# A two-layer graph network on eight cores: the first layer norm's mean moved from the data into the second layer's weights

## The chip, the cores and the metric

One Trainium2 chip, all 8 cores, one launch. The metric is the device time in microseconds of the slowest core. The cores do not talk to each other; each computes 512 of the 4096 rows of the result.

## The reference

```python
# x: 4096 x 128 f32; adj: 4096 x 4096 int32 (few ones per row, and the diagonal)
a = (adj == 1)
agg = (a @ x) / a.sum(axis=1, keepdims=True)
x1 = layernorm(x + agg @ W0.T + b0)              # first layer, no gain or bias
Wh = x1 @ W1
f1, f2 = Wh @ a1, Wh @ a2
e = leaky_relu(f1[:, None] + f2[None, :], 0.2)   # only where adj > 0
h = elu(softmax(e, axis=1) @ Wh)
out = layernorm(x1 + h)                          # layernorm: (v - mean) / sqrt(var + 1e-5)
```

## The kernel before

**Own part.** Each core first works on its own 512 rows. SyncE loads x (transposed) and the core's columns of the adjacency in eight groups (`OWN_ORDER`, line 58) through five slots. TensorE projects x with W0 (L679), ScalarE and VectorE split the result into two fp16 halves (L528, L971), VectorE turns the adjacency into 0/1 (L978), and TensorE sums it against the halves (L690) into four PSUM banks, one for each tile of 128 own rows. Meanwhile the core finds which other nodes its rows reach and builds a list of them (L1029, L712).

**Rounds.** The listed nodes (12 records of 128 nodes here) need their own first-layer rows too. GpSimd gathers each record with two indirect transfers (L440: own adjacency columns, x and half of the node's adjacency row; L451: the other half) into five slots; a slot is filled again once its record is consumed. Record k belongs to tile c = 4 + k; tiles 0 to 3 are the own rows. In round r every engine does its share in program order, which is written out by hand in `round_of` of each engine:

- VectorE: `binary(r)` (L1119, L1122, L1128: record r to 0/1, each half after its transfer), in round 3 the four `f1_diag` operations (L1192), then `scores` (L1167), then `chain_sums(c)` for the tiles of `sums_of(r)`: 0 and 1 in round 0, 2 and 3 in round 1, 4 and 5 in round 2, then one a round.
- TensorE: `turn` (L773, transposes of the 0/1 words), `attend` (L847), `aggregate` (L781, 32 products), with `chain_turn(c)` (L752) and `chain_project(c)` (L758) of the tiles of `chains_of(r)` set between its groups of eight products.
- ScalarE: `excess` (L593), `front` (L576, the transposed words back to SBUF), `chain_project(c)` (L557 to L568).
- GpSimd: adds the bias to the record's x (L491), `chain(c)` (L459: rstd as (var + eps) to the power -0.5), then the gather of record r + 5. In round 0 it comes to `chain(0)` only after `first_gathers`, that is the gathers of records 0 to 4.

**The chain of one tile.** In `chain_sums(c)` (from L1080) VectorE makes y = x + agg + b (L1098), its statistics (L1100, L1102), the variance plus eps (L1106), and then subtracts the mean from y in place (L1108), which increments `mean_free`. TensorE's `chain_turn(c)` waits for `mean_free`, transposes y; ScalarE copies it to `x1t` (L557); TensorE multiplies it with `w1_sb`, whose 131 columns are W1, W1 a1, W1 a2 and 0.2 W1 a2 (L758); ScalarE scales the product by rstd into exponents, f2, f1 and `whs` (L561 to L566). For own tiles it also scales y itself into `x1_own` (L565), which the end needs for x1 + h (L1235). y has four slots: tile c + 4 may overwrite y only when tile c is turned and, for own tiles, copied to `x1_own`.

**End.** After round 11 come three rounds without a record, in which tile 15 runs through its chain and the last scores are attended, and then the normalisation (L1216 to L1257, GpSimd L504 and L506, ScalarE L635).

## Time and profile before

| | us |
|---|---|
| median of 3 runs | 153.07 (153.02 to 154.55) |
| the profiled execution, its own time | 153.07 |
| its span, slowest core (core 5) | 151.3 |
| the other cores' spans | 144.8 to 150.8 |
| TensorE busy, core 5 | 112.6 (74%) |
| VectorE busy, core 5 | 117.5 (78%) |
| ScalarE busy, core 5 | 64.7 (43%) |
| GpSimd busy, core 5 | 66.0 (44%) |

The span is the time from a core's first instruction to its last; the execution's own time has 1.8 us more around it. Busy shares are means over stages with different limits. Times in the rows further down are counted from the start of the span of the core that is named, and an L number is a line of the kernel before.

### The profile page before, as it was taken

The page shows a single profiled execution, that of the slowest core. Times are in us where ns is not written, and L with a number is a line of the kernel's source. Part 1 is how long each engine was busy: PE and PEld are TensorE (multiplying, and loading weights), DVE is VectorE, ACT ScalarE, POOL GpSimd, SP SyncE. Part 2 cuts the span into 40 slices and gives each one's busy share as a digit, 9 for nine tenths or more (in the row PEclk, how much of TensorE's full clock was granted, in tenths as well). Part 3 has the DMA queues.
Part 4 walks back from the last instruction along what each step waited for, and adds up shares of the span by engine and source line. Part 5 has one row for each costly group of instructions (what it writes and reads, how often), then busy time and mean ns, then how long its engine had stood idle before and what let it go on. Part 6 is the DMA issues. An engine that isn't in the chain of part 4 may idle for free.

```text
span 151.3 us, 2750 instructions; the slowest of 8 cores (144.8 to 151.3 us)
## 1 busy us (share of the span) xinstructions
PE 112.6 (74%) x903; PEld 98.8 (65%) x903; DVE 117.5 (78%) x305; ACT 64.7 (43%) x187; POOL 66.0 (44%) x69
## 2 busy tenths in 40 slices
PE   0091189896595499979199499999999997899800
PEld 0191188884385367867188489999998996678700
DVE  0757777989798999787683399998987967467792
ACT  3000755597700112466313754728264362653511
POOL 0300000404740889889757048988708345011011
PEclk9997558999999758999856999999999999999985
DMA  4799989999899999999999999999999600000002
GB/s 66 276 310 325 287 178 336 339 338 355 259 326 326 319 357 334 333 312 342 319 363 330 344 331 321 340 340 341 323 336 324 264 11 0 0 4 0 0 0 69
DMA packets 6213, 38.14 MB, mean 252 GB/s; under 512 B 953, under 2 KB 1593, under 8 KB 2483
## 3 DMA queue, kind: packets, MB, share of 16 engines
q0 software_dynamic: 3600, 26.62, 52.5%
q1 hardware_dynamic: 2160, 10.82, 22.1%
q10 hardware_dynamic: 432, 0.46, 1.6%
q8 instruction: 9, 0.15, 0.4%
q14 instruction: 12, 0.10, 0.2%
HBM read 40.11 MB, written 0.26 MB: 267 GB/s over the span
## 4 chain that ended last, share of the span: by engine, by line
PE 43%; DMA 33%; ACT 6%; issue 5%; DVE 5%; SPq 3%; POOL 2%; POOLq 0%; ACTq 0%
PE ps L781 23%; DMA arena<-own_t 21%; DMA arena<-rec_rest,index 12%; PE ps L847 8%; PE ps L773 4%; ACT a L539 3%; PE ps L758 2%; PE ps L690 2%; SPq L378 2%; PE ps L871 1%; PE ps L712 1%; ACT weights L593 1%; PE ps L752 1%; DVE x_own_sb L1192 1%; POOL arena L440 1%
## 5 line engine op out<-in xcount | busy, mean ns | idle before, releaser
L781 PE MATMUL ps<-xparts,a01t 128*128 128x257 f16 x384 | 52.5, 289 | 2.5 <-ACT a01t L576 2.2
L781 PEld LDWEIGHTS ps<-xparts,a01t 128*128 128x128 fp8e5 x384 | 39.5, 104 | 10.1 <-issue 2.2
L459 POOL TENSOR_TENSOR rstd<-vare,minus_half 128x1 f32<-128x1 f32 x16 | 21.7, 1413 | 30.5 <-DVE vare L1106 30.5
L576 ACT ACTIVATE a01t<-ps 128x512 f32<-128x512 f32 x22 | 12.6, 598 | 27.3 <-PE ps L773 27.1
L539 ACT ACTIVATE a<-arena 128x512 int8<-128x512 int32 x21 | 13.0, 618 | 18.1 <-DMA arena<-own_t 18.1
L773 PE MATMUL ps<-ident,a 128*128 128x128 f32 x96 | 14.3, 282 | 7.5 <-DVE a L1128 4.4
L679 PE MATMUL ps<-w0t_sb,arena 128*128 128x128 f32 x64 | 11.2, 347 | 11.5 <-DMA arena<-xt 7.2
L679 PEld LDWEIGHTS ps<-w0t_sb,arena 128*128 128x128 f32 x64 | 10.4, 255 | 11.6 <-issue 11.1
L773 PEld LDWEIGHTS ps<-ident,a 128*128 128x128 f32 x96 | 11.2, 144 | 8.6 <-DVE a L1128 5.1
L690 PE MATMUL ps<-xparts,own 128*128 128x257 f16 x128 | 15.6, 277 | 1.2 <-DVE own L978 1.2
L690 PEld LDWEIGHTS ps<-xparts,own 128*128 128x128 fp8e5 x128 | 12.5, 99 | 3.6 <-DVE own L978 1.8
L1167 DVE SCALAR_TENSOR_TENSOR weights<-weights,e2s,mask 128x512 f32<-128x512 f32 (+1 forms) x11 | 7.8, 727 | 5.9 <-ACT weights L593 5.8
L426 POOL TENSOR_TENSOR x_own_sb<-x_own_sb,b_rows 128x512 f32<-128x512 f32 x1 | 1.7, 1683 | 23.5 <-DMA x_own_sb<-x_own 23.5
L847 PE MATMUL ps<-whs,weights 128*128 128x129 f32 x96 | 11.9, 275 | 0.0
L593 ACT ACTIVATE weights<-e_rows,e2s 128x512 f32<-128x512 f32 (+1 forms) x15 | 11.5, 801 | 0.2
L847 PEld LDWEIGHTS ps<-whs,weights 128*128 128x128 f32 x96 | 11.3, 191 | 0.0
L440 POOL DMA_INDIRECT arena<-rec_first,index x6 | 7.8, 1296 | 6.9 <-issue 6.9
L1128 DVE TENSOR_SCALAR a<-arena 128x2048 fp8e5<-128x2048 int32 x6 | 7.3, 1222 | 3.8 <-DMA arena<-rec_rest,index 3.8
L557 ACT ACTIVATE x1t<-ps 128x128 f32<-128x128 f32 x16 | 4.4, 278 | 13.2 <-PE ps L752 13.2
L561 ACT ACTIVATE e2s<-ps,rstd 128x2 f32<-128x2 f32 x16 | 4.2, 263 | 13.6 <-PE ps L758 13.6
L978 DVE TENSOR_SCALAR own<-arena 128x2048 int8<-128x2048 int32 x8 | 9.8, 1219 | 0.0
L451 POOL DMA_INDIRECT arena<-rec_rest,index x6 | 9.0, 1497 | 1.6 <-issue 1.6
(136 smaller groups left out, 205.6 us busy)
## 6 DMA issues: line engine op xcount, KB each, us to landing
arena<-own_t SPq DMA_DIRECT2D x8, 1024.0 KB, 16.9
arena<-xt SPq DMA_DIRECT2D x4, 512.0 KB, 7.7
x_own_sb<-x_own ACTq DMA_DIRECT2D x1, 256.0 KB, 15.3
w_all_sb<-w_all SPq DMA_DIRECT2D x1, 129.0 KB, 9.1
out<-arena SPq DMA_DIRECT2D x1, 128.0 KB, 1.8
out<-arena ACTq DMA_DIRECT2D x1, 128.0 KB, 2.0
arena<-rec_first,index POOLq DMA_INDIRECT x6, 18.1
arena<-rec_rest,index POOLq DMA_INDIRECT x6, 19.9
```

Of the source, the lines that this page charges most:

```text
L440: pool.indirect_dma_start(rec_in(k)[:, 0:REC_FIRST], None, rec_first[:, :], where, **bound).then_inc(rec_landed[s], 16)
L451: pool.indirect_dma_start(rec_in(k)[:, REC_FIRST:REC], None, rec_rest[:, :], where, **bound).then_inc(rest_landed[s], 16)
L459: nc.gpsimd.tensor_tensor(rstd[:, c % OT:c % OT + 1], vare[:, c % OT:c % OT + 1], minus_half[:, 0:1], ALU.pow).then_inc(rstd_ready, 1)
L539: nc.scalar.activation(junk[:, b], own_in[:, i % IN_SLOTS, b], ACT.Relu, accum_out=reach[:, (q - 1) * NB + b:(q - 1) * NB + b + 1]).then_i ...
L576: nc.scalar.activation(a01t[:, k % 2, half * N // 8:(half + 1) * N // 8].bitcast(F32), ps[:, 2 + half, :], ACT.Copy).then_inc(copied, 1)
L593: nc.scalar.activation(weight[:, c % 2, cols], e1_rows[:, cols], ACT.Relu, bias=e2a_minus[:, c:c + 1], scale=e2[:, c:c + 1]).then_inc(weig ...
L679: mm = nc.tensor.matmul(ps[:, XW_BANK + q % XW_BANKS, b * F:(b + 1) * F], xt_sb[:, (q * NB + b) * P:(q * NB + b + 1) * P], w0t_sb[:], star ...
L690: mm = nc.tensor.matmul(ps[:, OWN_BANKS[c], 0:XW], own01[:, q * NB + b, c * P:(c + 1) * P].bitcast(F8), xparts[:, q * NB + b, :], start=(i ...
L773: mm = nc.tensor.transpose(ps[:, 3 if piece == 1 else 2, n * P:(n + 1) * P], words[:, j * P:(j + 1) * P], ident[:])
L781: mm = nc.tensor.matmul(ps[:, 4 + k % 2, 0:XW], a01t_tiles[:, k % 2, q, :, b], xparts[:, q * NB + b, :], start=(q == 0 and b == 0), stop=( ...
L847: mm = nc.tensor.matmul(att_ps(t), prob_of(c)[:, t * P:(t + 1) * P], whs[:, c, :], start=(c == first and t % ATT == 0), stop=(c == last), ...
L978: nc.vector.tensor_scalar(own01[:, q * NB:(q + 1) * NB, :].rearrange("p b i -> p (b i)"), own_in[:, i % IN_SLOTS].rearrange("p b i -> p (b ...
```

## The change

The subtraction of the mean (L1108) goes. Instead the mean is taken out of `w1_sb` once: TensorE sums the 128 rows of `w1_sb` with a matrix of ones (every row of the product holds the column sums), and VectorE subtracts a 128th of it (`centre_weights`, behind `own_binary(0)`). Since the centred columns sum to zero, y times them equals (y - mean) times the old ones. `chain_turn` now waits for `y_ready` (L1098). ScalarE no longer makes `x1_own`; VectorE does, with one operation for each own tile, (y - mean) times rstd (`own_rows`), in rounds 1 and 2 ahead of that round's sums. y_ready is incremented by L1098, rstd_ready by GpSimd's L459.

```diff
@@ ScalarE, chain_project
                 if c < OT:
                     nc.scalar.activation(f1[:, c:c + 1], wh_ps[:, F:F + 1], ACT.Copy, scale=this)
-                    nc.scalar.activation(x1_own[:, c], y[:, c], ACT.Copy, scale=this).then_inc(x1_own_ready, 1)
@@ TensorE, own_part
                 pe.wait_ge(w1_ready, 1)
+                nc.tensor.matmul(w1_sums_ps, ones[:], w1_sb, start=True, stop=True).then_inc(w1_summed, 1)
@@ TensorE, chain_turn
-                pe.wait_ge(mean_free, c + 1)
+                pe.wait_ge(y_ready, c + 1)
@@ TensorE, chain_project
                 if c >= 1:
                     pe.wait_ge(wh_copied, c)
+                else:
+                    pe.wait_ge(w1_centred, 1)
@@ VectorE
+            def centre_weights():
+
+                dve.wait_ge(w1_summed, 1)
+                nc.vector.scalar_tensor_tensor(w1_sb, w1_sums_ps, -1.0 / F, w1_sb, ALU.mult, ALU.add).then_inc(
+                    w1_centred, 1)
@@ VectorE, own_part
                     own_binary(i)
+                    if i == 0:
+                        centre_weights()
@@ VectorE, chain_sums
                 if c >= OT:
                     dve.wait_ge(y_turned, c - OT + 1)
-                    dve.wait_ge(x1_own_ready, min(c - OT + 1, OT))
...
-                nc.vector.tensor_scalar(y[:, c % OT], y[:, c % OT], moments[:, c % OT, 0:1], None,
-                                        ALU.subtract).then_inc(mean_free, 1)
+
+            def own_rows(c):
+
+                dve.wait_ge(rstd_ready, c + 1)
+                nc.vector.tensor_scalar(x1_own[:, c], y[:, c], moments[:, c, 0:1], rstd[:, c:c + 1], ALU.subtract,
+                                        ALU.mult).then_inc(x1_own_ready, 1)
@@ VectorE, round_of
+                for c in sums_of(r - 1) if 0 < r < 3 else []:
+                    own_rows(c)
                 for c in there(sums_of(r), count):
                     chain_sums(c)
@@ VectorE, finish
+                dve.wait_ge(x1_own_ready, OT)
```

VectorE's queue at the end of round 1's `binary` and the start of tile 2's sums, before:

```order
L1119 TENSOR_SCALAR a<-early_rec 128x2048 [waits rec_landed1]
L1122 TENSOR_SCALAR mask<-early_rec,valid 128x512
L1128 TENSOR_SCALAR a<-early_rec 128x2048 [waits rest_landed1]
L1090 RECIPROCAL inv_deg<-ps 128x1 [waits xb_own_ready,own_summed]
L1091 TENSOR_REDUCE agg<-ps 128x128
L1093 TENSOR_SCALAR rdeg<-inv_deg,xw_unscale 128x1 [waits inverted]
L1098 SCALAR_TENSOR_TENSOR y<-agg,rdeg,x_own_sb 128x128 [waits summed]
```

The same place in the changed kernel (lines 1132 to 1107 are 1119 to 1098 of before, L1121 is `own_rows`):

```order
L1132 TENSOR_SCALAR a<-early_rec 128x2048 [waits rec_landed1]
L1135 TENSOR_SCALAR mask<-early_rec,valid 128x512
L1141 TENSOR_SCALAR a<-early_rec 128x2048 [waits rest_landed1]
L1121 TENSOR_SCALAR x_own<-y,moments,rstd 128x128 [waits rstd_ready] x2
L1100 RECIPROCAL inv_deg<-ps 128x1 [waits xb_own_ready,own_summed]
L1101 TENSOR_REDUCE agg<-ps 128x128
L1103 TENSOR_SCALAR rdeg<-inv_deg,xw_unscale 128x1 [waits inverted]
L1107 SCALAR_TENSOR_TENSOR y<-agg,rdeg,x_own_sb 128x128 [waits summed]
```

Two instructions that wait for GpSimd's rstd now stand between the record and the sums.

TensorE's queue around the last tile's turn, behind round 11, before:

```order
L847 MATMUL ps<-whs,weights 128x129 [waits prob_ready]
L847 MATMUL ps<-whs,weights 128x129 x3
L752 MATMUL ps<-ident,y 128x128 [waits x1t_copied,mean_free]
L758 MATMUL ps<-w_all_sb,x1t 128x131 [waits wh_copied,x1t_copied]
L847 MATMUL ps<-whs,weights 128x129 [waits prob_ready]
```

The same place in the changed kernel:

```order
L849 MATMUL ps<-whs,weights 128x129 [waits prob_ready]
L849 MATMUL ps<-whs,weights 128x129 x3
L752 MATMUL ps<-ident,y 128x128 [waits x1t_copied,y_ready]
L760 MATMUL ps<-w_all_sb,x1t 128x131 [waits wh_copied,x1t_copied]
L849 MATMUL ps<-whs,weights 128x129 [waits prob_ready]
```

No instruction moved here; only the semaphore that the turn waits for is another. The trace shows each of these f32 products as two passes, so the four products of L847 ahead of the turn are eight in its rows.

## Rows read from the trace of the kernel before

**Rows 1.** Spans of three cores: length from first to last instruction, mean granted TensorE clock.

```profile
core 0: 146.6 us, clock 0.938
core 1: 150.8 us, clock 0.911
...
core 5: 151.3 us, clock 0.905
```

**Rows 2.** Chain of waits, core 5: start (us), length (us), what ran or was waited for.

```profile
54.21 18.84 DMA arena<-rec_rest,index
...
75.65 2.07 PE ps L871 x8
...
86.79 1.06 PE ps L781 x8
...
127.11 0.45 PE ps L773 x4
...
138.17 0.89 PE ps L847 x8
```

**Rows 3.** Chain of waits, core 1.

```profile
73.03 27.76 DMA arena<-rec_rest,index
```

**Rows 4.** Timeline, core 5, VectorE: start, length, instruction, [idle before it <- who ended it].

```profile
55.31 0.28 DVE L1108 TENSOR_SCALAR y<-y,moments 128x128 f32<-128x128 f32 x1
55.51 1.22 DVE L1119 TENSOR_SCALAR a<-early_rec 128x2048 fp8e5<-128x2048 int32 x1
...
58.17 0.16 DVE L1090 RECIPROCAL inv_deg<-ps 128x1 f32<-128x1 f32 x1
...
64.63 1.23 DVE L1128 TENSOR_SCALAR a<-arena 128x2048 fp8e5<-128x2048 int32 x1 [1.07 <-DMA arena<-rec_rest,index]
...
73.08 1.23 DVE L1128 TENSOR_SCALAR a<-arena 128x2048 fp8e5<-128x2048 int32 x1 [1.68 <-DMA arena<-rec_rest,index]
...
88.80 1.22 DVE L1119 TENSOR_SCALAR a<-early_rec 128x2048 fp8e5<-128x2048 int32 x1
```

**Rows 5.** Timeline, core 1, VectorE.

```profile
93.01 1.59 DVE L1128 TENSOR_SCALAR a<-early_rec 128x2048 fp8e5<-128x2048 int32 x1 [1.95 <-DMA early_rec<-rec_rest,index]
```

**Rows 6.** Timeline, core 5, all engines, the last chain.

```profile
137.62 0.35 DVE L1098 SCALAR_TENSOR_TENSOR y<-agg,rdeg,xb 128x128 f32<-128x128 f32 x1
...
138.01 1.05 PE L847 MATMUL ps<-whs,weights 128*128 128x129 f32 x8
...
138.62 0.28 DVE L1108 TENSOR_SCALAR y<-y,moments 128x128 f32<-128x128 f32 x1
...
138.96 0.33 PE L752 MATMUL ps<-ident,y 128*128 128x128 f32 x1
```

**Rows 7.** Instructions on tile y, core 5: duration in ns as minimum/median/maximum, first and last start.

```profile
L565 ACT ACTIVATE x_own<-y,rstd x4: 405/406/408, 62.9 to 71.4; 128x128 f32<-128x128 f32 x4
```

**Rows 8.** Timeline, core 5, GpSimd.

```profile
57.11 1.95 POOL L451 DMA_INDIRECT arena<-rec_rest,index  x1 [0.27 <-issue]
...
59.50 1.10 POOL L459 TENSOR_TENSOR rstd<-vare,minus_half 128x1 f32<-128x1 f32 x2
...
88.77 1.68 POOL L459 TENSOR_TENSOR rstd<-vare,minus_half 128x1 f32<-128x1 f32 x1 [6.19 <-DVE vare L1106]
```

**Rows 9.** Timeline, core 0, VectorE.

```profile
71.16 0.86 DVE L1192 TENSOR_SCALAR x_own_sb<-ident,f 128x128 f32<-128x128 f32 x4
```

**Rows 10.** Timeline, core 5, TensorE, opening.

```profile
15.27 0.43 PE L723 MATMUL ps<-w_all_sb 128*128 128x2 f32 x2
```

**Rows 11.** Timeline, core 5, VectorE, opening.

```profile
18.71 1.41 DVE L971 SCALAR_TENSOR_TENSOR xparts<-ps,xw_scale,xparts 128x512 f16<-128x512 f32 x2 [0.28 <-ACT xparts L528]
```

**Rows 12.** Timeline, core 5, TensorE.

```profile
74.36 0.66 PE L773 MATMUL ps<-ident,a 128*128 128x128 f32 x4 [2.64 <-DVE a L1128]
...
77.51 1.93 PE L781 MATMUL ps<-xparts,a01t 128*128 128x257 f16 x8
```

**Rows 13.** Windows, core 5: stretch, length, busy us (instructions) of five engines, PEclk, DMA.

```profile
76.00:78.00 2.00, 2.00 (x11) 1.80 (x11) 1.86 (x7) 0.24 (x1) 0.69 (x1) 0.50 1.03 363
```

More of the change, by code:

```diff
@@ L254, in build @@
         index_ps = ps[:, 5, 2 * NK:3 * NK]
+        w1_sums_ps = ps[:, 5, F:2 * F + 3]
         w_landed, w1_landed, small_landed = sem("w_landed"), sem("w1_landed"), sem("small_landed")
@@ L263, in build @@
         tables = sem("tables")
-        wa_made, w1_ready = sem("wa_made"), sem("w1_ready")
+        wa_made, w1_ready, w1_summed, w1_centred = sem("wa_made"), sem("w1_ready"), sem("w1_summed"), sem("w1_centred")
         x_top_step, x_top_ready, bound_made, scale_step, scale_ready = (
@@ L282, in build @@
             sem("summed"), sem("inverted"), sem("y_ready"), sem("stats_ready"), sem("moments_ready"))
-        vare_ready, rstd_ready, mean_free, x1_own_ready = (
-            sem("vare_ready"), sem("rstd_ready"), sem("mean_free"), sem("x1_own_ready"))
+        vare_ready, rstd_ready, x1_own_ready = sem("vare_ready"), sem("rstd_ready"), sem("x1_own_ready")
         y_turned, x1t_copied, wh_made, wh_copied = sem("y_turned"), sem("x1t_copied"), sem("wh_made"), sem("wh_copied")
```

## The prediction

> **What bounds the kernel now.** I first read the spans of the cores. The time of a run is that of its slowest core. Here that is core 5 with 151.3 us, closely followed by core 1 with 150.8, while core 0 needs 146.6 [rows 1]. So a gain must reach both core 5 and core 1 before it shows, and a loss on core 0 shows only beyond 4.7 us.
>
> Next came the chain of waits of these two cores. On core 5 it waits 18.84 us for a gathered record (the second half of record 3, issued at 54.21), then runs on TensorE from 75.65 on, and from 86.79 up to the end of the transposes at 127.56 without any other engine in it [rows 2]. The reader is to see that from 54 to 73 a transfer decides, and from there TensorE. On core 1 the same chain waits 27.76 us for a record issued at 73.03, until 100.8 [rows 3]. Core 1 is bound by its gathers until then, and by TensorE afterwards.
>
> Third, I read VectorE's timeline where the rounds begin, because the change puts a new wait there, and last the closing 15 us, because there the chain of one tile runs alone.
>
> **The subtraction that goes.** L1108 shows 0.28 us, but the next instruction starts 0.20 after it (55.31 and 55.51), so it costs VectorE 0.2 us [rows 4]. It goes 16 times, 3.1 us in all. On core 5 the chain stays on TensorE from 86.79 to 127.56 [rows 2], so 12 of the 16 (2.4 us) buy nothing there; four lie before 63 and enter the sum below. On core 1 they lengthen a wait for a transfer, 1.95 us at 93.01 [rows 5]. Price: 0, the cover being TensorE on core 5 and the transfers on core 1. If VectorE were the bound everywhere, it would be worth up to the whole 2.4.
>
> **The earlier turn.** Turning y now waits for L1098 and no longer for the three instructions behind it and L1108. In rounds 1 to 11 the turn stands behind four or more instructions of TensorE's own queue, and is reached long after either. Only the last tile is close. There L1098 starts at 137.62 and ends at 137.97, L1108 starts at 138.62 and ends at 138.90, and the turn starts at 138.96 [rows 6]. But the eight products ahead of the turn start at 138.01 [rows 6] and hold TensorE for 0.89 (the same eight in the chain, rows 2), so until 138.90, 0.06 before the turn now; and the turn shows 0.33 where an unhindered one in this trace is about as long as L1108, 0.28. I take the two together, **0.1 us**, not the 0.9 that the semaphore alone would allow. Behind it the chain (copy, projection, exponent, last scores, normalisation) has no other partner, so the 0.1 arrives whole. Bounds: 0 and 0.15.
>
> **The four copies taken from ScalarE.** L565 is 0.41 us long, four times [rows 7], between 62.9 and 71.4. No chain above passes through ScalarE there. Price 0. Up to 1.6 us if it did; I take 0, because the row at 73.08 says that VectorE waits for a transfer at the end of this stretch [rows 4].
>
> **The new wait.** own_rows stands in VectorE's queue behind binary(1) and ahead of chain_sums(2), and needs rstd of tiles 0 and 1. GpSimd makes them only after it has issued five gathers: L459 twice, from 59.50 for 1.10, so until 60.60 [rows 8]. VectorE is there at 58.17 [rows 4], less two L1108 (0.4) in tiles 0 and 1, so at 57.8. It will stand still for 2.4 to 2.8 us. The own rows themselves are each one operation of the size of L1108, 0.20 us from start to start. The trace has no such form with two per-row operands; bounds are 0.20 (L1108) and 0.35 (L1098, rows 6), and I take 0.20, the same operation with one operand fewer. Sum at the next record: 60.60 + 0.20 = 60.80 against 58.17, or +2.63; less the two L1108 of tiles 2 and 3, **+2.23**.
>
> Queued behind it are the sums of tiles 2 and 3, binary(2), its turn on TensorE, and the gather that waits for its slot. Then the cover: L1128 of record 2 had waited 1.07 for its transfer and could have started at 63.56 [rows 4]; with +2.23 it starts at 65.79 and not at 64.63, +1.16. In round 2 two more own rows (+0.4) and two L1108 fewer (-0.4) cancel; rstd of tiles 2 and 3 is there by then. In round 3 L1128 had waited 1.68 and could have started at 71.40; with +1.16 it is ready at 72.56, still 0.5 before the transfer at 73.08 [rows 4]. This record's gather was issued at 54.21, before anything moved. So on core 5 the stall ends in a transfer's wait: **0**. With own rows at 0.35 the spare is 0.5 - 4 x 0.15, slightly negative: up to 0.1 lost.
>
> On core 1 the stall is about as long, since its GpSimd issues the same five gathers first. What is left at record 3 ends at the latest in the 1.95 us of idle time at 93.01, ahead of the landing at 100.8 that decides [rows 3, 5]. Gathers that are issued up to 1 us later cost nothing while a record lies 27.76 us in the queue [rows 3]. On core 0 L1192 of round 3 starts at 71.16 with no transfer waited for ahead of it [rows 9]; this core may lose the whole 2.23, and its 146.6 becomes about 148.8, still under 151.
>
> A rule of the Trainium skill bears on the size of the stall. L459 took 1.68 us where it started at 88.77 next to a L1119 of VectorE (88.80, 1.22 long), against 0.55 for each of the two at 59.50 [rows 4, 8]. The page "SBUF — State Buffer", section "Who interferes with whom", says that GpSimd fully blocks while VectorE runs an operation that takes both port pairs, tensor_scalar among them; by that rule the trace agrees. The issue at 57.11 (1.95 us) would then end with L1128, which now starts 0.4 earlier, and the stall would leave +1.83 in place of +2.23 at record 2. The sum above does not use it.
>
> **Centring the weights.** TensorE gets one product of 128 by 131 ahead of a long wait: two passes, 0.43 us for the smaller pair at L723 [rows 10]. VectorE gets one operation like L1098, 0.35, right before L971, which had stood idle for 0.28 until ScalarE [rows 11]. So 0.07 us moves, if the product is there; VectorE reads 2048 numbers in between, so it is. Price 0, bounds 0 and 0.5 (product waited for). Even a late start of 0.07 ends in the transfers of the adjacency.
>
> **Sum.** 151.3 - 0.1 = 151.2 for core 5, 150.7 for core 1. The profiled execution took 153.07, 1.77 more than its span, and equals the median 153.07. Forecast: 151.2 + 1.77 = **153.0 us**.
>
> **Rival A, the stall is not covered (slower).** One mechanism: the own rows wait for rstd behind GpSimd's gathers, and record 3 has landed early enough on core 5. It decides from the point at which its transfer comes more than 0.5 us sooner than 73.08. For it: core 0 has no such idle time. Against it: both slow cores wait for transfers. Price: 2.23 on a chain that has no slack later, 153.0 + 2.2 = **155.2 us**. Chance 0.15.
>
> **Rival B, core 5 keeps its clock.** On core 5 TensorE stood idle for 2.64 us before 74.36, and eight products then took 1.93 us at 77.51 against 1.06 at 86.79 [rows 2, 12]: the granted clock was 0.50 from 76 to 78 [rows 13], so 1.2 GHz and not 2.4. The first turn of record 3 now comes about 1 us later, so that this idle stretch shrinks. If the clock stays up, core 5 gains some 2 to 3 us (16 products 1.7, the eight passes of L871 at 2.07 about 1.0) and core 1 becomes the slowest: 150.7 + 1.77 = **152.5 us**. Against it: other gaps remain. Chance 0.25.
>
> **Rival C, VectorE is the bound after all (faster).** 0.2 us a round would then reach the end on core 1 and core 5: 153.0 - 2.0 = **151.0 us**. Against it: the chain of core 5 touches TensorE alone. Chance 0.08.
>
> **How the numbers follow.** Forecast 0.52, A 0.15, B 0.25, C 0.08. 1% (1.5 us) is about what a measurement of this kernel tells from no change, so forecast and B are no change (0.77), C is faster (0.08), A slower (0.15). The range leaves out most of C and the far end of A: from 152.0, half a microsecond under B, to 154.6, a stall that is covered by a third.
>
> **What would show it.** Right: VectorE idle for 2.4 to 2.8 us before the first own row, released by L459; the wait for the transfer of record 3 shorter than 1.68 or gone; the last turn 0.1 earlier relative to its products; core 0 up by about 2. Wrong: no idle time before the own rows; record 3 taken up later than it lands on core 5 or 1; rounds shorter than before where no transfer is waited for.

## The result, and the profile after

The changed kernel took **153.56 us** (median of 20 runs, 152.62 to 155.66), the kernel before 152.98 in the same measurement. The ratio is 1.0071, with a 95% interval of 1.0037 to 1.0104: slower by 0.7%, or 1.1 us. Ratios and means of the cores, here and below, leave out the executions counted as slow (one die at a lower clock, or a time over 1.5% above the kernel's fastest), 2 of the changed kernel's 20; the two medians are over all executions and lie only 0.58 us apart. The forecast of 153.0 is 0.6 us low and inside its range, but it had the change cost nothing, and the interval leaves no change out.

The profiled execution took 154.76 us. The cores' view (span and mean granted clock) shows what the time of the slowest core hides:

```profile
core 0: 149.2 us, clock 0.908
core 1: 153.0 us, clock 0.896
core 2: 149.7 us, clock 0.907
core 3: 151.1 us, clock 0.918
core 4: 148.1 us, clock 0.909
core 5: 150.6 us, clock 0.897
core 6: 149.3 us, clock 0.906
core 7: 149.8 us, clock 0.892
```

Core 5, slowest in the profiled execution before [rows 1], is 0.7 us shorter. Core 0 has risen by 2.6, forecast about 2.2; core 3 by 5.4 (from 145.7) and core 6 by 4.5 (from 144.8). These were the fast ones, and the sum had no line for them. (One execution each; the means over many follow with the experiments.)

**The new wait on VectorE.** Timeline of the changed kernel, core 5, VectorE (start, length, instruction, idle time before it and who ended it):

```profile
54.51 1.22 DVE L1132 TENSOR_SCALAR a<-early_rec 128x2048 fp8e5<-128x2048 int32 x1
...
59.64 0.35 DVE L1121 TENSOR_SCALAR x_own<-y,moments,rstd 128x128 f32<-128x128 f32 x1 [2.39 <-POOL rstd L459]
60.16 0.40 DVE L1121 TENSOR_SCALAR x_own<-y,moments,rstd 128x128 f32<-128x128 f32 x1 [0.17 <-POOL rstd L459]
60.48 0.15 DVE L1100 RECIPROCAL inv_deg<-ps 128x1 f32<-128x1 f32 x1
...
71.95 1.22 DVE L1141 TENSOR_SCALAR a<-arena 128x2048 fp8e5<-128x2048 int32 x1
...
75.01 1.13 DVE L1205 TENSOR_SCALAR x_own_sb<-ident,f 128x128 f32<-128x128 f32 x4 [1.84 <-ACT whs L565]
```

The wait is 2.39 us and L459 ends it: both as forecast. The row to compare with record 3's transfer is L1141 at 71.95. It lies 17.44 behind the pass over record 1 (54.51). Before, the same two instructions (55.51 and 73.08, rows 4) were 17.57 apart, with 1.68 us of waiting for the transfer. So on this core the transfer did cover VectorE's delay. But it is the only such core. In the kernel before, record 3's pass waited for its transfer by 1.68 us on core 5, by 0.15 on core 3, and not at all on the other six, of which core 1 is one:

```profile
70.64 1.22 DVE L1128 TENSOR_SCALAR a<-arena 128x2048 fp8e5<-128x2048 int32 x1
```

On those, the first transfer that could take up a delay is record 4's, some 6 us later (up to 1.89 us of waiting on core 1, none on cores 4 and 6). What the forecast did not have either is the last row above, L1205: VectorE now waits 1.84 us for ScalarE's projected tiles, and those come from TensorE.

**What TensorE did meanwhile.** Core 3 of the kernel before, TensorE's timeline around record 2 (L773 turns a record, L781 sums it, L871 makes the rows of f1):

```profile
62.24 0.39 PE L758 MATMUL ps<-w_all_sb,x1t 128*128 128x131 f32 x2
62.46 0.60 PE L773 MATMUL ps<-ident,a 128*128 128x128 f32 x4
...
64.50 1.06 PE L781 MATMUL ps<-xparts,a01t 128*128 128x257 f16 x8 [0.59 <-ACT a01t L576]
...
71.03 1.16 PE L871 MATMUL ps<-x_own_sb,ones 128*128 128x128 f32 x8
```

The same places in the changed kernel, core 3 (L775, L783 and L873 are the same operations):

```profile
62.53 0.39 PE L760 MATMUL ps<-w_all_sb,x1t 128*128 128x131 f32 x2
65.69 0.66 PE L775 MATMUL ps<-ident,a 128*128 128x128 f32 x4 [2.77 <-DVE a L1132]
...
68.25 1.90 PE L783 MATMUL ps<-xparts,a01t 128*128 128x257 f16 x8 [0.38 <-DVE rdeg L1103]
...
76.68 1.16 PE L873 MATMUL ps<-x_own_sb,ones 128*128 128x128 f32 x8 [1.49 <-DVE x_own_sb L1205]
```

The reader is to see three losses in a row. TensorE stands idle for 2.77 us ahead of the first half of record 2's turn, where it had gone straight on (on the other cores 1.37 to 2.53). Part of this replaces an older wait: ahead of the second half it stood idle for up to 1.95 before (core 7) and for 0.4 to 0.9 now. Then the same eight products take 1.90 and not 1.06. And the rows of f1, which need the projections of tiles 2 and 3 that lie behind those products, start at 76.68 and not at 71.03. Counted from the projection in the first line of each view, that is 5.36 late, after a stall of 2.4. Core 3 is the extreme; the mean of the eight cores is about 3.3 late at this place (second table below).

The windows of core 3 show the clock (stretch, length, TensorE busy, PEclk, DMA share, GB/s). Before:

```profile
60.00:66.00 6.00, 5.22 (x46) 1.00 0.98 327
66.00:74.00 8.00, 6.98 (x59) 1.00 0.98 331
```

After:

```profile
60.00:66.00 6.00, 3.23 (x29) 1.00 1.02 338
66.00:74.00 8.00, 6.75 (x45) 0.79 1.01 336
```

Behind the idle stretch the granted clock falls from 2.4 to 1.2 GHz for a part of 66 to 74. Over all eight cores the mean from 65 to 70 us is 1.00 before and 0.62 after. The transfers move as much as before (331 and 336 GB/s): they are not what got slower.

**Where a delay can be hidden.** The one row from 90 to 125 us tells which cores had cover left. Before, cores 1, 3 and 5:

```profile
core 1: us, PE busy (x), PEclk, DMA share, GB/s
90.00:125.00 35.00, 32.12 (x270) 0.95 0.91 313
...
core 3: us, PE busy (x), PEclk, DMA share, GB/s
90.00:125.00 35.00, 34.15 (x306) 1.00 0.80 272
...
core 5: us, PE busy (x), PEclk, DMA share, GB/s
90.00:125.00 35.00, 35.00 (x315) 1.00 0.84 288
```

TensorE has 2.5 to 3.3 us of idle time on cores 1, 2 (31.74 busy) and 7 (32.52), and 0.85 to 1.13 on cores 0, 3, 4 and 6. Core 5 has none: in this execution it had already had its own idle stretch and its half clock [rows 12, 13]. After, six of the eight cores show 35.00 of 35, as here core 3; core 1 is one of the other two:

```profile
core 1: us, PE busy (x), PEclk, DMA share, GB/s
90.00:125.00 35.00, 34.01 (x303) 0.99 0.89 312
...
core 3: us, PE busy (x), PEclk, DMA share, GB/s
90.00:125.00 35.00, 35.00 (x315) 1.00 0.89 305
```

From 90 us on TensorE is the bound nearly everywhere, and most of what it is late by at record 4 it is late by at the end (3.0 and 2.3 us in the second table below).

**The smaller parts.** The last turn in the changed kernel, core 5, TensorE:

```profile
137.37 1.05 PE L849 MATMUL ps<-whs,weights 128*128 128x129 f32 x8
138.26 0.27 PE L752 MATMUL ps<-ident,y 128*128 128x128 f32 x1
```

It follows its eight products after 0.89 us and takes 0.27; before it was 0.95 and 0.33 [rows 6]. That is 0.12 us, the forecast 0.1. Centring, VectorE of core 5: L972 took 0.28 and L979 behind it started 0.41 later, with no idle time ahead of it where 0.28 stood before [rows 11]:

```profile
18.14 0.28 DVE L972 SCALAR_TENSOR_TENSOR w_all_sb<-ps,w_all_sb 128x131 f32<-128x131 f32 x1
18.55 1.41 DVE L979 SCALAR_TENSOR_TENSOR xparts<-ps,xw_scale,xparts 128x512 f16<-128x512 f32 x2
```

### The profile page after: what moved, and what is told of

Its sections match the earlier page's. It is cut to its first block and busy times, and to the rows that moved or that the text cites. A ratio compares the mean times of both kernels' runs of the same rounds, so it can differ in the third digit from the quotient of the medians.

```text
span 153.0 us, 2739 instructions; the slowest of 8 cores (148.1 to 153.0 us)
## 1 busy us (share of the span) xinstructions
PE 116.0 (76%) x905; PEld 100.5 (66%) x905; DVE 117.0 (76%) x294; ACT 63.8 (42%) x183; POOL 63.2 (41%) x69
## 5 line engine op out<-in xcount | busy, mean ns | idle before, releaser
L783 PE MATMUL ps<-xparts,a01t 128*128 128x257 f16 x384 | 53.3, 292 | 2.5 <-ACT a01t L575 2.2
L783 PEld LDWEIGHTS ps<-xparts,a01t 128*128 128x128 fp8e5 x384 | 39.8, 105 | 10.6 <-issue 2.2
L459 POOL TENSOR_TENSOR rstd<-vare,minus_half 128x1 f32<-128x1 f32 x16 | 19.3, 1208 | 33.2 <-DVE vare L1115 33.2
L575 ACT ACTIVATE a01t<-ps 128x512 f32<-128x512 f32 x22 | 12.6, 599 | 29.3 <-PE ps L775 29.1
L775 PE MATMUL ps<-ident,a 128*128 128x128 f32 x96 | 15.4, 296 | 7.2 <-DVE a L1132 5.0
L678 PE MATMUL ps<-w0t_sb,arena 128*128 128x128 f32 x64 | 12.0, 366 | 10.9 <-DMA arena<-xt 7.4
L678 PEld LDWEIGHTS ps<-w0t_sb,arena 128*128 128x128 f32 x64 | 11.2, 273 | 11.2 <-issue 7.3
L775 PEld LDWEIGHTS ps<-ident,a 128*128 128x128 f32 x96 | 11.8, 151 | 8.6 <-DVE a L1132 5.3
L689 PE MATMUL ps<-xparts,own 128*128 128x257 f16 x128 | 16.2, 285 | 0.2 <-DVE own L986 0.2
L689 PEld LDWEIGHTS ps<-xparts,own 128*128 128x128 fp8e5 x128 | 12.9, 102 | 2.8 <-DVE own L986 0.5
L440 POOL DMA_INDIRECT arena<-rec_first,index x6 | 10.6, 1768 | 8.2 <-issue 8.2
L986 DVE TENSOR_SCALAR own<-arena 128x2048 int8<-128x2048 int32 x8 | 10.5, 1319 | 0.6 <-DMA arena<-own_t 0.6
L1141 DVE TENSOR_SCALAR a<-arena 128x2048 fp8e5<-128x2048 int32 x6 | 7.5, 1247 | 2.3 <-DMA arena<-rec_rest,index 2.2
L760 PE MATMUL ps<-w_all_sb,x1t 128*128 128x131 f32 x32 | 7.0, 304 | 2.0 <-ACT x1t L557 2.0
```

The costliest lines, as they stand in the source:

```text
L440: pool.indirect_dma_start(rec_in(k)[:, 0:REC_FIRST], None, rec_first[:, :], where, **bound).then_inc(rec_landed[s], 16)
L459: nc.gpsimd.tensor_tensor(rstd[:, c % OT:c % OT + 1], vare[:, c % OT:c % OT + 1], minus_half[:, 0:1], ALU.pow).then_inc(rstd_ready, 1)
L575: nc.scalar.activation(a01t[:, k % 2, half * N // 8:(half + 1) * N // 8].bitcast(F32), ps[:, 2 + half, :], ACT.Copy).then_inc(copied, 1)
L678: mm = nc.tensor.matmul(ps[:, XW_BANK + q % XW_BANKS, b * F:(b + 1) * F], xt_sb[:, (q * NB + b) * P:(q * NB + b + 1) * P], w0t_sb[:], star ...
L689: mm = nc.tensor.matmul(ps[:, OWN_BANKS[c], 0:XW], own01[:, q * NB + b, c * P:(c + 1) * P].bitcast(F8), xparts[:, q * NB + b, :], start=(i ...
L775: mm = nc.tensor.transpose(ps[:, 3 if piece == 1 else 2, n * P:(n + 1) * P], words[:, j * P:(j + 1) * P], ident[:])
```

## The experiments

Theory: the wait for the roots costs, by what it does to TensorE in rounds 2 and 3. Rivals: the half clock is the whole of it; the lateness is the whole of it; the own rows or the centring cost by themselves.

How the numbers are read: "ratio" is the time against the kernel before on the same chip. One core's span moves by some 3 us from execution to execution, and the time is that of the slowest of eight. So beside the ratio stands the difference of the mean over the cores, averaged over the executions, with its standard error. "Fast five" is the same for cores 0, 3, 4, 5 and 6, "slow three" for cores 1, 2 and 7: over 61 executions of the kernel before on four chips, the five take 148.0 to 148.9 us in the mean and the three 151.0 each. The split was made after these spans were seen.

| kernel | ratio [95%] | mean of cores, us | fast five | slow three |
|---|---|---|---|---|
| f1_after_again | 0.9981 [0.9925, 1.0038] | +1.23 ± 0.29 | +2.04 | -0.11 |
| k1_after_third | 1.0029 [0.9989, 1.0069] | +1.54 ± 0.19 | +2.16 | +0.51 |
| e2_wait_alone | 1.0118 [1.0064, 1.0171] | +1.87 ± 0.31 | +2.51 | +0.79 |
| g1_wait_half | 1.0053 [0.9992, 1.0113] | +0.23 ± 0.20 | -0.13 | +0.84 |
| g2_wait_double | 1.0126 [1.0023, 1.0229] | +3.37 ± 0.25 | +4.48 | +1.51 |
| e3_filled | 1.0093 [1.0031, 1.0156] | +1.08 ± 0.26 | +1.51 | +0.36 |
| f2_filled_again | 0.9979 [0.9930, 1.0027] | -0.04 ± 0.24 | +0.05 | -0.19 |
| h2_wait_filled | 1.0064 [1.0015, 1.0113] | +0.85 ± 0.21 | +1.17 | +0.33 |
| e1_behind | 1.0045 [0.9999, 1.0091] | +0.69 ± 0.25 | +0.99 | +0.19 |
| e4_own_as_before | 1.0028 [0.9980, 1.0076] | +0.25 ± 0.23 | +0.24 | +0.27 |
| f3_rstd_early | 1.0036 [0.9980, 1.0091] | +1.36 ± 0.18 | +2.05 | +0.21 |
| f4_own_late | 0.9976 [0.9924, 1.0028] | +0.26 ± 0.25 | +0.72 | -0.50 |
| h1_one_round_later | 0.9973 [0.9918, 1.0028] | -0.19 ± 0.24 | -0.78 | +0.81 |
| k2_later_again | 0.9982 [0.9932, 1.0033] | 0.00 ± 0.17 | +0.25 | -0.41 |

For g1_wait_half, g2_wait_double, h1_one_round_later and h2_wait_filled, which ran on one chip, the kernel before counts only 8 executions, with core 1 at 149.8 in the mean where the other chips have 150.8 to 151.7; their last column is the higher for it.

A second table comes from the eight timelines of each profiled execution: the mean start in us, counted from VectorE's first pass over record 0, of its pass over record 2, of the first diagonal of f1 (L1192 before, L1205 after), of its pass over record 4, and of TensorE's last projection.

| kernel | record 2 | f1 diagonal | record 4 | last projection |
|---|---|---|---|---|
| before | 12.8 | 23.2 | 26.2 | 87.9 |
| changed | 15.5 | 26.5 | 29.2 | 90.2 |
| f1_after_again | 15.4 | 26.1 | 28.9 | 90.1 |
| k1_after_third | 15.4 | 26.1 | 28.8 | 90.2 |
| e2_wait_alone | 15.5 | 26.3 | 29.3 | 90.1 |
| e3_filled | 15.4 | 25.4 | 28.3 | 89.7 |
| f2_filled_again | 15.4 | 24.8 | 27.4 | 88.7 |
| h2_wait_filled | 15.4 | 25.1 | 27.9 | 89.7 |
| e1_behind | 12.9 | 23.7 | 26.9 | 88.3 |
| e4_own_as_before | 13.2 | 24.0 | 27.1 | 88.5 |
| f3_rstd_early | 12.9 | 26.5 | 29.3 | 89.9 |
| h1_one_round_later | 12.1 | 23.4 | 26.8 | 88.0 |
| k2_later_again | 12.2 | 23.9 | 27.3 | 89.0 |
| f4_own_late | 12.3 | 22.9 | 26.2 | 88.1 |
| g1_wait_half | 14.1 | 24.3 | 27.6 | 88.9 |
| g2_wait_double | 18.2 | 28.9 | 32.0 | 92.2 |

**The changed kernel again.** Run twice more, on two different chips.

> The changed kernel itself, for the size of the loss beside the others of this group. Its 1.0071 should return: 1.005 to 1.010. In the profile, mean of the eight cores, counted from VectorE's first pass over record 0: the pass over record 2 starts 2.7 us later than in the kernel before (15.5 against 12.8), and TensorE's last projection about 2.3 later (90.2 against 87.9).

> The changed kernel once more, beside k2_later_again. The loss in the mean of the cores should return (+1.2 to +2.0 us), with core 1, the slowest of the kernel before, changed by less than 1 us and cores 0, 4, 5 and 6 up by 2 to 3. For the slowest core, the time: if the loss is real there too, 1.003 to 1.010; if core 1 alone sets it, 0.997 to 1.003.

The loss in the mean of the cores came back both times, as did its place in the second table. The ratio did not reach the lower end expected for either run (1.005, and 1.003 for a real loss), and both intervals include 1. In k1_after_third core 1 rose by 1.3, where less than 1 was expected, and core 5 by 1.8, where 2 to 3 were. The likely reason for the small ratios is in the last two columns: the fast five rise by 2.0 and 2.2, the slow three by -0.1 and 0.5. In the kernel before the slow three set the time in 44 of those 61 executions. After the change the means of the eight cores lie between 150.2 and 151.1 (33 executions), and the slowest of eight about equal ones may come out a little later than the slowest of three. That last step is argued, not shown.

**The wait alone,** in the kernel before:

```diff
     def round_of(r, count, n):
...
+                if r == 1:
+                    dve.wait_ge(rstd_ready, 2)
                 for c in there(sums_of(r), count):
                     chain_sums(c)
```

> The kernel before with one wait added and nothing else: VectorE waits for rstd of tiles 0 and 1 ahead of the sums of tile 2. Theory: TensorE idle for 2.2 to 2.8 us before the transposes of record 2, clock 0.72 to 0.86 from 60 to 72 us, time 1.005 to 1.012 of before. Rival (the wait is covered by transfers, the loss sits elsewhere): 0.998 to 1.003.

With nothing else of the change, the wait gave the whole loss, and four numbers within 0.2 of the changed kernel's. Some cores left the expected bounds: TensorE's idle time was 1.25 to 3.23 us, and the granted clock from 60 to 72 us 0.72 to 0.97. Own rows, centring, late tiles and ScalarE's copies are not needed to explain it.

**Shorter and longer.** The same line with another semaphore: `xb_ready, 1` and `xb_ready, 2`.

> The kernel before with a shorter wait in the same place: VectorE waits in round 1 for GpSimd's sum of record 1 and the bias, some 1.2 us. If the transfers cover a stall up to a point, as the prediction had it for 0.5 to 1.7 us, the mean of the cores rises by at most 0.3 us. If a stall there passes on to the end in proportion, by 0.8 to 1.0.

> The kernel before with a longer wait in the same place: for GpSimd's sum of record 2 and the bias, which comes behind a further pair of gathers, some 5 us. In proportion to e2_wait_alone (2.4 us idle, +1.87): +3.5 to +4.5 us in the mean, ratio 1.02 to 1.03. If the transfers cover some 1.5 us of any stall and the slowest cores are bound by them anyway: +3 in the mean, and cores 1, 2 and 7 (the slowest of the kernel before) rise less than the others.

VectorE's wait is 1.33 us in g1 on seven cores; in g2 it is 5.37 on core 3:

```profile
64.35 0.17 DVE L1090 RECIPROCAL inv_deg<-ps 128x1 f32<-128x1 f32 x1 [5.37 <-POOL xb L491]
```

Record 2 comes 1.3, 2.7 and 5.4 us late for the three waits, and the mean of the cores rises by 0.23, 1.87 and 3.37. The short one stays under the 0.3 that cover would allow, so about 1 us seems to be covered; but its one profiled execution has the f1 diagonal 1.1 and the last projection 1.0 late, and the ratio's interval reaches 1.011. Cover is likely here, and not shown. The long one came between its two cases: +3.4 in the mean, the slow three up by a third of what the fast five are, and a ratio of 1.0126 where proportion would have 1.02 or more. That fits cover by core, as the windows from 90 to 125 have it.

**Clock or lateness.** The filler keeps TensorE busy ahead of record 2's turn and writes to columns of a bank that nobody reads; VectorE stays as late as it was. Both e3_filled and f2_filled_again are the changed kernel with it, h2_wait_filled is e2_wait_alone with it:

```diff
                 if r < count:
+                    if r == 2:
+                        for n in range(20):
+                            nc.tensor.matmul(ps[:, 6, F:F + XW], a01t_tiles[:, 1, n % NQ, :, n % NB], xparts[:, n, :],
+                                             start=True, stop=True)
                     turn(r, range(NQ // 2), 0)
```

> The changed kernel with 20 products of TensorE put ahead of record 2's transposes, written to free columns of bank 6 and read by nobody. VectorE still waits 2.4 us. Theory (the clock carries the loss): TensorE has no idle stretch over 1 us there, clock 1.00 from 60 to 72 us, VectorE's wait for ScalarE in round 3 (1.5 to 2.1 us) gone or under 0.7, time 0.4 to 1% under the changed kernel. Rival (the lateness of VectorE alone carries it, 1 to 2 us handed down the queue): time within 0.3% of the changed kernel.

> The changed kernel with 20 products that fill TensorE's idle time ahead of record 2's turn. If the loss is mostly the halved clock after that idle time, the ratio is at least 0.006 under that of f1_after_again. If it is mostly the lateness, which the filler leaves as it is, the ratio is within 0.004 of it, though the granted clock between 66 and 74 us is above 0.9 where the changed kernel has 0.7.

> The kernel before with the wait for two roots ahead of round 1's sums, as in e2_wait_alone, and the 20 filling products ahead of record 2's turn. e2_wait_alone had +1.87 us in the mean of the cores. Mostly clock: +0.8 or less, and the first diagonal of f1 at most 2.4 us later than in the kernel before, counted from record 0 (25.6 against 23.2; with the wait alone 26.3). Mostly lateness: +1.5 or more.

Windows of core 3 of h2_wait_filled, TensorE:

```profile
60.00:66.00 6.00, 5.95 (x51) 1.00 0.99 328
66.00:74.00 8.00, 7.47 (x64) 1.00 1.02 332
74.00:80.00 6.00, 4.00 (x21) 0.72 0.99 327
```

Its timeline, with the filler (L865) and the first eight products of record 2:

```profile
65.07 2.41 PE L865 MATMUL ps<-xparts,a01t 128*128 128x257 f16 x20
...
68.69 1.06 PE L781 MATMUL ps<-xparts,a01t 128*128 128x257 f16 x8
```

And the same eight products in e2_wait_alone, core 3, without the filler:

```profile
67.40 1.93 PE L781 MATMUL ps<-xparts,a01t 128*128 128x257 f16 x8
```

On this core the clock stays up through round 2. Record 2 is as late as ever (15.4), but the diagonal of f1 comes at 25.1 (e3_filled 25.4, f2_filled_again 24.8) in place of 26.1 to 26.5. The mean of the three filled runs is +0.63, (1.08 - 0.04 + 0.85)/3; that of three unfilled ones +1.55, (1.23 + 1.54 + 1.87)/3. So the half clock carries some 0.9 us of the loss. From the scatter of the runs in each group that is 0.9 ± 0.4, so whether it is more or less than half stays open. The comparison is not clean: f1_after_again and f2_filled_again are one kernel on one chip, but e3_filled has no unfilled twin on its chip, and h2_wait_filled and e2_wait_alone ran on different ones.

The single cores tell more than the means. With the filler, the granted clock from 66 to 74 us still fell to 0.79 on cores 0, 5 and 7 of e3_filled and on core 0 of f2_filled_again. Exactly these four have the diagonal at 26.2 or 26.3 and VectorE waiting 1.5 us or more ahead of it. The others, where the clock is 1.00, have it at 24.4 to 24.6 with no such wait, but for core 3 of e3_filled, where record 3's transfer comes late. Before the change it lay at 22.7 to 23.2 (core 5: 25.0). So at the diagonal of f1 lateness gives about 1.6 us, and the half clock about as much again.

In h2_wait_filled the fall came later instead: four cores, core 3 among them, are at 0.72 from 74 to 80, where seven of e2_wait_alone's eight are back at 0.98 to 1.00. So a filled run is not a run with a whole clock. What e3_filled expected for the clock, a time 0.4 to 1% under the changed kernel's, did not come (ratio 1.0093), and its clock was not 1.00 on all cores. h2_wait_filled met its bound for the diagonal and missed the one for the mean (+0.85, bound +0.8). f2_filled_again's two cases were worded for the ratio, where it equals f1_after_again (0.9979 and 0.9981); by that it would be the lateness, but neither ratio shows a loss to be divided, and I read the mean of the cores. That both parts are there is shown at the diagonal of f1; how they divide the loss at the end is not settled.

**The parts without the wait.** e4_own_as_before keeps the centred weights and the early turn of the late tiles and leaves the four own tiles as they were:

```diff
+                    nc.scalar.activation(x1_own[:, c], y[:, c], ACT.Copy, scale=this).then_inc(x1_own_ready, 1)
...
-                pe.wait_ge(y_ready, c + 1)
+                if c < OT:
+                    pe.wait_ge(mean_free, c + 1)
+                else:
+                    pe.wait_ge(y_ready, c + 1)
...
+                if c < OT:
+                    nc.vector.tensor_scalar(y[:, c % OT], y[:, c % OT], moments[:, c % OT, 0:1], None,
+                                            ALU.subtract).then_inc(mean_free, 1)
...
-                for c in sums_of(r - 1) if 0 < r < 3 else []:
-                    own_rows(c)
```

> Centred weights, and tiles 4 to 15 turned at once without L1108, but tiles 0 to 3 as before: mean subtracted on VectorE, turn after it, x1_own copied by ScalarE. Theory: no wait in round 1, the last turn 0.1 us earlier relative to its products, time 0.997 to 1.002 of before. Rival (centring or the earlier turns cost): 1.005 or more.

+0.25 ± 0.23: no cost and no gain that can be measured from centring, the early turn and twelve subtractions less. The ratio of 1.0028 is just above the range expected, and its interval holds 1.

**The own rows elsewhere.** Four ways were tried. In e1_behind they stand behind the sums of their round:

```diff
-                for c in sums_of(r - 1) if 0 < r < 3 else []:
-                    own_rows(c)
                 for c in there(sums_of(r), count):
                     chain_sums(c)
+                for c in sums_of(r - 1) if 0 < r < 3 else []:
+                    own_rows(c)
```

> The changed kernel with own_rows set behind chain_sums of the same round, so that rstd is there when VectorE comes to it. Theory (the wait for rstd, and what it does to TensorE, is the whole loss): no idle time before the own rows, TensorE idle before record 2's transposes 0.9 us at most as before, granted clock 1.00 from 60 to 72 us on all cores, time 0.3 to 0.8% under the changed kernel, so 0.998 to 1.003 of before. Rival (the loss comes from centring the weights, from the own rows' work on VectorE or from the port they share with GpSimd): time stays 0.5 to 1% over before.

e2_wait_alone has +1.87 on the same chip and this one +0.69: most of the loss in the mean is gone, though not all (0.69 ± 0.25), and the pass over record 2 is back at 12.9. The ratio of 1.0045 is above the 0.998 to 1.003 expected and does not separate it from no change; the granted clock was not 1.00 on all cores (0.86 from 60 to 72 us on cores 3 and 4).

In f3_rstd_early GpSimd makes the first two roots ahead of its last early gather:

```diff
                 for k in range(EARLY + 1, REC_SLOTS):
+                    if k == REC_SLOTS - 1:
+                        chain(0)
+                        chain(1)
                     gather(k)
...
-                for c in there(sums_of(r), count):
+                for c in there(sums_of(r), count) if r else []:
                     chain(c)
```

> The changed kernel with GpSimd's reciprocal roots of tiles 0 and 1 ahead of its last early gather (record 4's), so that own_rows keeps its place and waits for nothing. If the wait is the cause, the loss goes: 0.995 to 1.003 of the kernel before, no VectorE idle before the first own row, the pass over record 2 at 13.3 after the first one (15.5 with the wait; four own rows at 0.3 remain). If the own rows cost by their place or length, or if other parts of the change cost, the ratio stays at 1.005 or more. The gather that is now 1.1 us later lies 16 to 18 us in the queue and should not be seen.

This missed. The wait in round 1 went, to 0.18 us, and another one stood up in round 2 (VectorE, core 3; L1124 is own_rows there):

```profile
57.17 0.40 DVE L1124 TENSOR_SCALAR x_own<-y,moments,rstd 128x128 f32<-128x128 f32 x1 [0.18 <-POOL rstd L459]
...
66.07 0.35 DVE L1124 TENSOR_SCALAR x_own<-y,moments,rstd 128x128 f32<-128x128 f32 x1 [1.91 <-POOL rstd L459]
```

Tiles 2 and 3 have their roots behind record 6's gathers. In the changed kernel that did not show, because VectorE reached their own rows late enough. The diagonal of f1 came at 26.5, the very number of the changed kernel. The miss fits the theory, since the wait went into the next round and the loss stayed; it would also fit a cost of the own rows in this place. The next kernel tells the two apart.

In h1_one_round_later, and k2_later_again, the same kernel, each own row stands one round later:

```diff
-                for c in sums_of(r - 1) if 0 < r < 3 else []:
+                for c in sums_of(r - 2) if r in (2, 3) else []:
                     own_rows(c)
```

> The changed kernel with each own row one round later (tiles 0 and 1 in round 2, 2 and 3 in round 3, still ahead of the sums that take y's buffer), so that GpSimd has had a whole round for the roots. The wait as cause: no VectorE idle time with L459 as its releaser, the pass over record 2 at 12.5 to 13 after the first one and not 15.5, the mean of the eight cores within 0.5 us of the kernel before (the changed kernel: +1.2 in the run beside it), ratio 0.993 to 1.003. If the own rows themselves cost (four of 0.35 us), the mean rises by over 1 us.

> The own rows one round later, on the same chip as the changed kernel. The wait as cause: the mean of the cores 1.2 to 2.0 us under k1_after_third and within 0.4 of the kernel before. For the time, 0.995 to 1.002, and under the ratio of k1_after_third if the slowest core feels the wait.

VectorE, core 3 of h1_one_round_later: the own rows have no idle time ahead of them, and record 3 waits for its transfer again.

```profile
65.61 0.73 DVE L1121 TENSOR_SCALAR x_own<-y,moments,rstd 128x128 f32<-128x128 f32 x2
...
72.53 1.24 DVE L1141 TENSOR_SCALAR a<-arena 128x2048 fp8e5<-128x2048 int32 x1 [1.14 <-DMA arena<-rec_rest,index]
```

The pass over record 2 came at 12.1 and 12.2, sooner than the 12.5 to 13 expected. The mean of the cores is -0.19 and 0.00: the whole loss is gone, with all other parts of the change still there. On one chip, k2_later_again is 1.5 us under k1_after_third in the mean. The difference of their ratios (0.9982 and 1.0029) is inside the intervals.

f4_own_late gives the own tiles buffers of their own (`stats_of(c)` is c for an own tile and OT + c % OT for a later one, in y, moments, vare and rstd) and puts the own rows into rounds 7 to 10:

```diff
-                for c in sums_of(r - 1) if 0 < r < 3 else []:
-                    own_rows(c)
...
+                if 7 <= r < 7 + OT:
+                    own_rows(r - 7)
```

> The changed kernel with buffers of their own for y, moments, variance and root of the four own tiles, and own_rows in rounds 7 to 10, one a round behind the sums, where VectorE has some 0.8 us of idle time a round. It has neither the wait nor the four own rows in rounds 1 and 2, nor the sixteen subtractions. If VectorE's 0.2 us a round are worth something once the stall is gone, it is under the kernel before: 0.990 to 0.997. If TensorE and the transfers hide them, as the prediction has it for the subtractions: 0.997 to 1.003.

0.9976 with an interval across 1: the second case, VectorE's 0.2 us a round are worth nothing that can be measured. No version here is faster than the kernel before; h1 is its equal within the noise.

## Why the prediction was wrong, step by step

- **Subtraction, 0.** Right. e4_own_as_before has twelve subtractions fewer, f4_own_late all sixteen, and neither is measurably faster than the kernel before. Rival C (VectorE is the bound) is out.
- **Earlier turn, -0.1.** Right: 0.12 in the trace, too little to show in the time.
- **ScalarE's copies, 0.** Right for the copies: without them nothing got faster. But ScalarE was named as being off the path, and after the stall VectorE waits 1.84 us for its output [L1205]. It was not ScalarE that was late but TensorE ahead of it.
- **The new wait, its size.** Nearly right. 2.39 us of idle time on core 5, forecast 2.4 to 2.8. The term that was off is the own row: 0.35 and 0.40 long and not 0.20, the upper bound and not the value taken. They ended 0.36 behind the roots (60.12 to 60.48), forecast 0.20. Record 2 came 2.7 late, forecast 2.23.
- **The new wait, "so on core 5 the stall ends in a transfer's wait: 0".** This is the step that failed, in three ways. First, it followed the delay along VectorE's queue only. There, on core 5, the cover held. But TensorE had been going straight from round 1 into the first half of record 2's turn, and it waited for VectorE with nothing else in its queue: 1.4 to 2.8 us idle at record 2, of which no later transfer gave back more than a part. Second, the idle time halved the clock for the products behind it, including the projections that f1's diagonal needs; the prediction knew that coupling (rows 12 and 13, rival B) and used it only as a gain. Third, the cover was priced on the two cores that were slowest in one execution. The wait of 1.68 at record 3 was core 5's alone; the other seven cores had 0.15 or nothing. Core 5 had just had an idle stretch and a half clock of its own there; over the executions of the kernel before it is one of the fast five. What the runs showed in place of the 0: +1.2 to +1.9 us in the mean of the cores with this wait, 2.0 to 2.5 on the fast five.
- **Core 0, "may lose the whole 2.23".** Right, with 2.6 in the trace and about 2 in the mean of the fast five. It was taken as harmless for one core; it held for five, and five cores at about 151 beside three at 151 are the likely way in which the time rose.
- **Centring, 0.** Right.
- **Rival A (not covered, 155.2).** Nearest to what happened. Its condition, no transfer waited for at record 3, held on seven of eight cores in the trace before, though not on core 5, for which it was put; the cost is 2.0 to 2.5 us on the five fast cores and under 1 on the slow three. It had no word of TensorE's idle time or clock. The time it gave is too high by 1.6, since it put the price on the slowest core.
- **Rival B (core 5 keeps its clock).** It happened on core 5 in part, in the one execution: its eight products at 77.18 take 1.06 and not 1.93, and the core ends 0.7 us sooner. The half clock had moved ahead, to 67.76, where eight products take 1.90:

```profile
65.20 1.11 PE L775 MATMUL ps<-ident,a 128*128 128x128 f32 x4 [2.46 <-DVE a L1132]
...
67.76 1.90 PE L783 MATMUL ps<-xparts,a01t 128*128 128x257 f16 x8
...
77.18 1.06 PE L783 MATMUL ps<-xparts,a01t 128*128 128x257 f16 x8
```

- **GpSimd's gathers.** The sentence on the Trainium skill's page "SBUF — State Buffer", section "Who interferes with whom", can now be held against a row. The issue that was to end 0.4 earlier (57.11, 1.95 long, so until 59.06 and not with L1128 at 58.26, rows 8) is 0.94 long now, but the one ahead of it grew to 2.63:

```profile
54.74 2.63 POOL L440 DMA_INDIRECT arena<-rec_first,index  x1 [0.27 <-issue]
57.64 0.94 POOL L451 DMA_INDIRECT arena<-rec_rest,index  x1 [0.27 <-issue]
...
59.02 1.10 POOL L459 TENSOR_TENSOR rstd<-vare,minus_half 128x1 f32<-128x1 f32 x2
```

The pair spans 3.84 us from 54.74 to 58.58 and the roots end 5.61 behind the start of the pass over record 1 (60.12 and 54.51); before it was 5.09 (60.60 and 55.51, rows 4 and 8). Here the issue that lies beside VectorE's long passes is the one that stretches, so starting VectorE sooner saved nothing. The trace agrees with the page on the blocking; what the prediction took from it, a stall of +1.83, was further from the 2.7 measured at record 2 than the +2.23 of the sum.

What stays open: how much of the loss reaches the slowest core. The three measurements of the changed kernel give 1.0071, 0.9981 and 1.0029, with intervals that just overlap; the mean of the cores is plain, its share in the maximum is not. The medians over all executions give 1.0038, 1.0037 and 1.0030, which points to some 0.5 us. And the split between clock and lateness rests on three filled and three unfilled runs, of which the filled ones scatter by a microsecond.

## What to carry to other kernels

A wait that is put into one engine's queue is to be followed into every queue that takes something from it: cover on the waiting engine (a transfer that comes later anyway) is none for a partner that had no gap before. On several cores, ask the cover of each core and over more than one execution; a window late in the program with the bound engine's busy time (here 32 against 34 of 35 us) tells it in one row. When an operation needs a result of another engine, put it a round behind that engine's own backlog, not just behind its own producer: moving one line by one round cost nothing that could be measured and removed the loss in the mean of the cores.

## What the runs showed of the hardware

In the changed kernel TensorE had idle stretches of 1.4 to 2.8 us, each with a second one of 0.4 to 0.9 close behind, and the granted clock came down from 2.4 to 1.2 GHz on all eight cores in a part of 60 to 72 us (eight products 1.06 us at the one, 1.90 at the other). In the kernel before, 1.95 us of idle time on core 7 at 63 to 65 us was followed by no fall (1.00 from 65 to 70). The Trainium skill's page "TensorE: Matmul & The Clock Gate", section "HAM oscillation — how this bites in real kernels", tells of such falls where a matmul kernel waits for transfers; the trace agrees that the clock falls behind such waits, though here they were for VectorE.

Twenty products without use, 2.41 us of TensorE's time, did not make the changed kernel slower. On the one chip where it ran with and without them, the mean of the cores was +1.23 without and -0.04 with them, while the ratio was the same (0.9981 and 0.9979); on another chip it was +1.08 with them. So work that fills a gap can be cheaper than the gap.
